# Merging two accumulating column transfers of attention into one, in an eight-core attention and feed-forward layer

**Trace summary.** One profiled execution on the slowest core, in us unless ns is written; L12 is line 12 of the kernel. 1 busy time (PEld: TensorE's weight loads), 2 busy tenths in 40 slices (PEclk: granted clock), 3 DMA queues, 4 the chain that ended last, 5 costly groups with the idle time before them and its releaser, 6 DMA issues.

```text
span 973.5 us, 16098 instructions; the slowest of 8 cores (964.5 to 973.5 us)
## 1 busy us (share of the span) xinstructions
PE 921.8 (95%) x6298; PEld 460.4 (47%) x6298; DVE 494.7 (51%) x674; ACT 225.3 (23%) x167; POOL 68.9 (7%) x88
## 2 busy tenths in 40 slices
PE   1589999999999999999999999999999999999994
PEld 1345444566666666666534444444444434444441
DVE  4848313343434335320046767677677767776310
ACT  2427300222222210100100222233333233334400
POOL 1000100000000000000000000100000010011340
PEclk9699999999999999999999999999999999999998
DMA  9999999999999999983488578888466699999799
GB/s 241 247 291 223 233 206 253 258 267 278 275 278 289 291 274 308 282 208 77 116 154 195 114 148 162 157 158 184 110 131 146 136 198 169 181 199 188 146 168 120
DMA packets 92122, 196.10 MB, mean 201 GB/s; under 512 B 39264, under 2 KB 56416, under 8 KB 75536
## 3 DMA queue, kind: packets, MB, share of 16 engines
q0 software_dynamic: 22592, 67.41, 45.8%
q1 hardware_dynamic: 25632, 103.03, 32.6%
q10 hardware_dynamic: 43824, 24.63, 9.2%
HBM read 213.17 MB, written 36.44 MB: 256 GB/s over the span
## 4 chain that ended last, share of the span: by engine, by line
PE 87%; DMA 6%; ACTq 3%; ACT 1%; DVE 1%; issue 1%; DVEq 0%; POOLq 0%
PE pb L494 42%; PE sc L522 6%; PE pb L522 6%; PE sc L462 6%; PE pb L462 6%; PE pb L404 5%; DMA xt<-x_in 4%; PE pb L610 3%; PE sc L446 3%; PE pb L446 3%; PE sc L595 2%; PE sc L573 2%; ACTq L773 2%; PE sc L599 1%; PE pb L500 1%; DMA w<-wall 1%
## 5 line engine op out<-in xcount | busy, mean ns | idle before, releaser
L494 PE MATMUL pb<-xnT,w 128*128 128x512 bf16 x2048 | 473.9, 379 | 2.2 <-DMA w<-wall 2.2
L494 PEld LDWEIGHTS pb<-xnT,w 128*128 128x128 bf16 x2048 | 190.0, 98 | 223.4 <-issue 17.6
L786 ACT ACTIVATE ex<-sc 128x2048 bf16<-128x2048 f32 x64 | 120.1, 1877 | 315.1 <-PE sc L599 303.0
L961 DVE TENSOR_REDUCE mbuf<-sc 128x16 bf16<-128x2048 f32 x64 | 146.5, 2289 | 89.7 <-PE sc L573 89.7
L871 DVE TENSOR_TENSOR stage<-stage 128x1024 f32<-128x1024 f32 x64 | 78.4, 1227 | 154.0 <-DMA stage<-wq 154.0
L907 DVE SCALAR_TENSOR_TENSOR jb<-pb,cst_sb,jb 128x512 f32<-128x512 f32 (+1 forms) x55 | 40.5, 737 | 94.3 <-PE pb L500 91.8
L522 PE MATMUL sc<-w,xnT 128*128 128x256 bf16 x512 | 76.9, 273 | 0.0
L522 PE MATMUL pb<-w,xnT 128*128 128x256 bf16 x512 | 76.8, 273 | 0.0
L522 PEld LDWEIGHTS sc<-w,xnT 128*128 128x128 bf16 x512 | 49.4, 98 | 20.8 <-issue 3.3
L404 PE MATMUL pb<-w,xnT 128*128 128x512 bf16 x256 | 59.2, 392 | 0.0
L362 POOL DMA_DIRECT2D w<-wall x32 | 17.4, 544 | 588.0 <-PE pb L500 460.9
(11 more groups left out here) (76 smaller groups left out, 585.0 us busy)
## 6 DMA issues: line engine op xcount, KB each, us to landing
stage<-wq SPq DMA_DIRECT2D x64, 1024.0 KB, 12.2
w<-wall POOLq DMA_DIRECT2D x48, 1024.0 KB, 13.2
out<-jb SPq DMA_DIRECT2D x53, 256.0 KB, 8.5
jb<-xr SPq DMA_DIRECT2D x51, 256.0 KB, 8.1
xt<-x_in SPq DMA_DIRECT2D x8, 1024.0 KB, 15.0
xt<-x_in ACTq DMA_DIRECT2D x8, 1024.0 KB, 16.5
out<-att POOLq DMA_DIRECT2D x5, 1024.0 KB, 20.2
out<-att POOLq DMA_DIRECT2D x15, 256.0 KB, 29.9
```

The source lines that it names most:

```text
L494: t.matmul(bank(6 + half), ring[slot][:, i * P:(i + 1) * P], xnT[:, i * TPC + half * 512:i * TPC + (half + 1) * 512], start=(i == 0), stop ...
L786: a.activation(ex[b % 2][:], sc[:], AF.Exp, scale=QSCALE).then_inc(s_exp, 1)
L961: v.reduce_max(mbuf[tile % 2][:].rearrange("p (g i u) -> p i g u", g=4, i=8)[:, n % 8], sc[:].rearrange("p (g u e) -> p g u e", g=4, u=4), ...
```

**Timings so far.**

| what | us |
|---|---|
| median of 3 runs | 998.83 |
| lowest, highest | 976.17, 1001.63 |
| the profiled execution's own time | 975.19 |
| its span, slowest core (core 5) | 973.5 |
| spans of cores 0 to 7 | 972.9, 967.8, 971.4, 964.5, 968.1, 973.5, 966.0, 972.5 |

**Reference program.**

```python
xn = layernorm(x)                                   # x: (2, 4096, 4096)
q = einsum('bse,edh->bsdh', xn, Wq) + bq            # 32 heads, D = 128
k = repeat(einsum('bse,edh->bsdh', xn, Wk) + bk, 4) # 8 heads, repeated 4 times
v = repeat(einsum('bse,edh->bsdh', xn, Wv) + bv, 4)
scores = einsum('bsdh,bseh->bsde', q, k) / sqrt(128)
attn = einsum('bsde,bseh->bsdh', softmax(scores), v)
y = einsum('bsd,od->bso', xn, W) + bias + lora(xn)
out = x + attn + y
```

**Patch.** The ranges 768 to 895 and 896 to 1023 of the seven groups become one range, 768 to 1023, issued where the second of them was. SyncE's wait at the end counts 20 transfers in place of 27.

```diff
@@ sync engine, end of the program @@
             parts = [{u // 8 for u in range(half, 64, 2) if not late[u]} for half in range(2)]
-            sy.wait_ge(s_acc, 16 * (len(parts[0]) + 3 * len(parts[1]) - 2))
+            sy.wait_ge(s_acc, 16 * (len(parts[0]) + 2 * len(parts[1]) - 1))
             sy.wait_ge(s_xacc, 16 * NPRE)
             sy.wait_ge(s_last, 16)
@@ gpsimd @@
             adds_due = [(43, grp, 0, 512) for grp in groups[0] if grp]
             second = [grp for grp in groups[1] if grp]
-            for due, lo, hi in ((59, 512, 768), (67, 768, 896), (STEPS, 896, TPC)):
+            for due, lo, hi in ((59, 512, 768), (STEPS, 768, TPC)):
                 adds_due += [(due, grp, lo, hi) for grp in second[:-1]]
             adds_due.append((STEPS, second[-1], 512, TPC))
```

**Forecast.** TensorE was taken to bound the kernel up to the last unit, the accumulating adds its end; 998.83 - 5.2 = 993.6 us, the exposed wait for adds removed, with a range of 968 to 1002 us.

**Outcome.** The edit saved 1.2% of the run time.

| | before | after |
|---|---|---|
| all runs, us | 998.83, 976.17, 1001.63, 975.06 | 990.13, 990.56, 963.11, 964.86 |
| the profiled execution's own time | 975.19 | 963.11 |
| its span, slowest core | 973.5 (core 5) | 961.5 (core 3) |

The ratio is 0.9881, with a 95% interval of 0.9835 to 0.9926: about 1.2%, or some 11 to 12 us, less. It comes from comparable runs only (975.06 and 976.17 us before, 963.11 and 964.86 us after), since in the slower ones of the kernel after some cores of one die ran at a lower clock (0.961 to 0.966), which was seen with the kernel before too.

The account below looks back on a forecast made before the run.

Parts of the forecast that it names:

- TensorE bounds the kernel up to the last unit, and the adds set the end behind it: Kernel end: TensorE bound up to 959.7 us, then SyncE waits 5.0 us for unit stores and 5.2 us for adds.
- The adds are issued at the same moment, only wider: GpSimd's issue from 917.93 us hardly moves; fourteen transfers with 512-byte pieces become seven with 1,024-byte pieces, same bytes.
- The queue gains about 13 us: Queue of adds at the end: 7,168 small packets cost 38 us, at 0.11 ns a byte about 25 us.
- the price for each byte, 0.11 ns: Queue q0 from 872 to 905 us, 1,024-byte adds and weights: 165 ns for 1,530 bytes, applied to the wider adds.
- The gain is the adds' 5.2 us and perhaps one more from emptier engines: Kernel end: the exposed 5.2 us wait for adds goes, perhaps one us more from emptier engines.
- something that nothing here removes: Kernel end: once the adds land before the last stores, the stores' landing sets the end and stays.
- Larger pieces might hold up the residual loads, some 3 us each: Last four units: loads some 3 us late each, TensorE waits; 12 us less 5 gained, about 1006 us; slower over 2%: 0.02.

**Why the prediction was right in direction and too small.**

The main cause: the same 3.67 MB of accumulating adds (`out += att` for columns 768 to 1023), moved in pieces of 1,024 bytes in place of 512, leave the DMA queue by about the time the last unit is done. The end of the kernel then no longer waits for the adds, nor do the last unit stores queue beside them. From the start of VectorE's last addition to the end it was 12.1 us in the mean of the eight cores before and 3.4 us after. With the wide pieces but the old number of transfers (fourteen), the kernel took 0.9894 [0.9879, 0.991] of the time before; with wide pieces and seven transfers 0.9886 [0.9862, 0.991]. The number of transfers is worth nothing that can be measured, so the gain comes with the size of the pieces.

Point by point:

- **TensorE bounds the kernel up to the last unit, and the adds set the end behind it.** Right. On the slowest core before, SyncE waited 5.2 us for the adds at the very end; after, on none of the eight cores. Over the cores that wait had been 5.2, 0.7, 4.0, 0, 1.1, 5.2, 0 and 5.9 us.
- **The adds are issued at the same moment, only wider.** Right: first issue at 917.93 us before and 917.97 us after, on the slowest cores.
- **The queue gains about 13 us.** Right, and near in size. Issued at the same moment, the adds ran on to about 971 us on the slowest core before and to about 960 us after, 11 us less. The queue q0 (packets, MB, share of 16 engines), before from 968 to 971 and from 971 to 974 us:

```profile
q0 software_dynamic: 243, 0.21, 46.2%
...
q0 software_dynamic: 2, 0.00, 0.4%
```

After, from 956 to 959 and from 959 to 962 us:

```profile
q0 software_dynamic: 95, 0.13, 25.3%
...
q0 software_dynamic: 4, 0.01, 1.2%
```

By the price of a piece it is somewhat less. From 930 to 952 us on these cores a 512-byte piece took 82 ns of an engine and a 1,024-byte one 129 ns; 7,168 x 82 ns / 16 is 37 us, 3,584 x 129 ns / 16 is 29 us, 8 us less. The forecast had taken the price for each byte, 0.11 ns, from a stretch in which weights moved too; measured on the wide adds alone it was 0.13 ns. The Trainium skill, DMA: Bandwidth & Descriptors, "Why small descriptors are slow (HBM only)", gives a fixed overhead of about 3 cycles for each packet beside one cycle per 32 bytes. By that alone two pieces of 512 bytes would cost 38 cycles where one of 1,024 costs 35, an estimate of 8% less; these adds showed 164 ns against 129 ns, 21% less, so for them the measured price goes ahead of the estimate.

- **The gain is the adds' 5.2 us and perhaps one more from emptier engines.** This is the step that failed. The "one more" was the wait for the last unit stores: 5.0 us before, 1.0 us after, 4 us in place of at most 1. It was taken as something that nothing here removes. But the very last store, issued beside the backlog of adds, landed in 5.2 to 9.1 us over the eight cores before, and in 1.8 or 1.9 us after, when the queue was nearly empty. On the two slowest cores, before and then after:

```profile
DMA to landing us min/median/max: 6.0/6.0/6.0
```

```profile
DMA to landing us min/median/max: 1.9/1.9/1.9
```

The two cores whose adds were not waited for at all before had waited 6.0 and 7.2 us for their stores. With all of these adds left out the wait for the stores was 0.7 or 0.8 us, so it is the adds that held them. The Trainium skill, DMA: Bandwidth & Descriptors, section "Anatomy of one DMA — SWDGE (gpsimd) path", puts the fixed part of a transfer on that path at about 2 us; these stores are on the other path, and their 1.9 us, the data included, is near it. Another 0.8 us came from SyncE's closing wait, 1.7 us before and 0.9 us after.

- **What is left over.** The last addition began 2.1 us earlier on the slowest core (1.5 us in the mean of the eight, 957.4 against 956.0 us). On the slowest core this lead was already there at about 903 us, before the first transfer that the change touches (917.93 us), and so is not its work. With the adds of these columns left out altogether that addition began at 957.7 us in the mean, later than with them, and the time stayed at 0.9883 [0.9863, 0.9903]. Of the 11 to 12 us between the kernels the change is thus seen to remove about 10, which lies inside the interval above; for the rest no run shows a cause.
- **Larger pieces might hold up the residual loads, some 3 us each.** They did not, and no row stood behind the 3 us. On the slowest cores TensorE was busy for 98.90 of the 99 us from 860 to 959 us before, and for 96.99 of the 97 us from 860 to 957 us after, and with all of these adds left out the kernel was no faster than with them merged.
- **The predicted time, 993.6 us in a range from 968 to 1002 us,** started from the median of 998.83 us of three runs and subtracted 5.2 us. With the fourth run the median before is 987.50 us, and after it is 977.50 us. Of the 16.1 us between forecast and outcome, 11.3 are the starting point and 4.8 the gain, 10.0 us between these medians in place of 5.2. That the time fell inside the range is no merit of the mechanism: the range was the spread of the runs before.

**What to carry to other kernels.**

When transfers are what the program waits for last, look at the size of their pieces before their number or their issue time: share of the engines x 16 x stretch / packets gives roughly what a piece takes, and comparing two sizes says what merging may be worth. A wait that is listed behind another is only the exposed rest: the earlier wait, here for the plain stores, may be long because of the same backlog (5.0 us here, and 1.0 us without it), so count that too when the backlog goes. Once the queue empties by the time the last compute is done, further savings in it bring nothing, as leaving the adds out showed.

**What the runs showed of the hardware.**

- Accumulating pieces from on-chip memory into `out` took 51 to 62 ns of one DMA engine at 256 bytes, 77 to 83 at 512 and 111 to 129 at 1,024, over all cores from 930 to 952 us, beside the stores and loads of this stretch. On the cores shown q0 moved 1.58, 2.00 and 2.51 to 2.57 MB in these 22 us. From 512 to 1,024 bytes the time for each byte still fell, from 0.16 to 0.13 ns and less.
- A plain store of 128 KB landed in 5.2 to 9.1 us beside a backlog of such adds on the other queue, and in 1.8 or 1.9 us where that queue was nearly empty.
- GpSimd's time to issue (19.09 us for fifteen transfers, fourteen of them of 512 pieces; 17.84 us for fifteen where fourteen had 256 pieces) hardly followed the number of pieces, and it cost nothing measurable here.
- With 28 narrow transfers GpSimd stopped for 22.68 us after fifteen issues. The cause is open.
